# Softmax shifts of an attention taken and sent in two halves of heads

**Profiler page.** How to read it: one execution, slowest core, us unless ns; L and a number is a source line. 1 busy time by engine, 2 the same in 40 slices (tenths; PEclk the granted TensorE clock), 3 DMA queues, 4 the chain that set the end, 5 groups by cost and what they waited for, 6 DMA issues and landing times.

```text
span 1122.4 us, 12816 instructions
## 1 busy us (share of the span) xinstructions
PE 808.8 (72%) x4532; PEld 491.6 (44%) x4582; DVE 698.5 (62%) x1446; ACT 374.5 (33%) x595; POOL 424.7 (38%) x510
## 2 busy tenths in 40 slices
PE   6164883887879968879699688796799549347830
PEld 2132332444424744444257334443387438336720
DVE  6296005587785378976864789666377796532317
ACT  2001851202762223037621230484214312134512
POOL 2000520111771312736712137366310554174756
PEclk9598997899989989999899899998899869757965
DMA  2695115000001310200013100001108100006876
GB/s 74 194 318 195 39 62 134 8 1 5 29 30 59 104 58 11 84 6 29 30 58 106 38 17 15 15 29 46 54 15 332 60 2 28 1 19 148 193 167 207
DMA packets 74663, 84.67 MB, mean 75 GB/s; under 512 B 15301, under 2 KB 59328, under 8 KB 74596
## 3 DMA queue, kind: packets, MB, share of 16 engines
q1 hardware_dynamic: 65544, 75.93, 21.4%
q0 software_dynamic: 8192, 6.74, 3.3%
q10 hardware_dynamic: 864, 1.18, 0.3%
HBM read 42.58 MB, written 42.40 MB: 76 GB/s over the span
## 4 chain that ended last, share of the span: by engine, by line
PE 37%; DVE 30%; POOL 9%; ACT 8%; DMA 6%; issue 6%; SPq 3%; ACTq 1%; POOLq 0%; DVEq 0%
DVE negmax L1105 12%; PE psum L592 7%; PE psum L727 5%; PE psum L602 4%; PE psum L627 3%; ACT probs L856 3%; PE psum L633 3%; POOL probs L971 3%; DVE stB L454 2%; DMA acc_d<-wck,bb 2%; DVE hB L470 2%; PE psum L614 2%; PE psum L707 2%; POOL rsB L954 2%; PE psum L1526 2%
## 5 line engine op out<-in xcount | busy, mean ns | idle before, releaser
L1105 DVE TENSOR_REDUCE negmax<-psum 128x2 f32<-128x256 f32 (+3 forms) x256 | 193.4, 817 | 26.2 <-PE psum L696 24.7
L971 POOL TENSOR_SCALAR_AFFINE_SELECT probs<-probs 128x256 f32<-128x256 f32 x256 | 143.3, 585 | 170.9 <-ACT probs L856 168.2
L856 ACT ACTIVATE probs<-psum 128x1024 f32<-128x1024 f32 x128 | 125.0, 1038 | 219.6 <-PE psum L707 218.9
L694 PE MATMUL psum<-kst,qst 128*128 128x128 bf16 (+3 forms) x489 | 114.0, 302 | 61.3 <-DMA qst<-probs 35.9
L727 PE MATMUL psum<-probs,vaug 128*32 128x512 f32 (+3 forms) x1024 | 87.0, 485 | 27.9 <-POOL probs L971 18.4
L694 PEld LDWEIGHTS psum<-kst,qst 128*128 128x128 bf16 x512 | 50.4, 99 | 122.8 <-issue 54.3
L696 PE MATMUL psum<-causal,identb 128*128 128x128 bf16 x512 | 99.4, 222 | 1.5 <-issue 0.2
L954 POOL TENSOR_TENSOR rsB<-veB,mhalf 128x4 f32<-128x4 f32 (+1 forms) x25 | 21.5, 860 | 186.4 <-DVE veB L465 186.4
L707 PE MATMUL psum<-qst,kst 128*128 128x384 bf16 (+2 forms) x357 | 69.5, 320 | 27.2 <-ACT probs L856 16.2
L727 PEld LDWEIGHTS psum<-probs,vaug 128*32 128x32 f32 x1024 | 33.1, 119 | 80.2 <-issue 54.0
L707 PEld LDWEIGHTS psum<-qst,kst 128*128 128x128 bf16 x384 | 31.3, 102 | 68.0 <-ACT probs L856 26.9
(11 more groups left out here) (384 smaller groups left out, 1602.4 us busy)
## 6 DMA issues: line engine op xcount, KB each, us to landing
heads_d<-hout SPq DMA_DIRECT2D x32, 256.0 KB, 2.0
probs<-in_we SPq DMA_DIRECT2D x18, 384.0 KB, 6.4
acc_d<-x SPq DMA_DIRECT2D x3, 2176.0 KB, 16.7
qst<-probs SPq DMA_DIRECT2D x42, 128.0 KB
slots_d<-x SPq DMA_DIRECT2D x1, 3468.0 KB, 15.6
big<-slots_d SPq DMA_DIRECT2D x32, 96.4 KB, 3.4
kst<-probs SPq DMA_DIRECT2D x42, 64.0 KB
hA<-in_x SPq DMA_DIRECT2D x4, 512.0 KB, 4.7
```

The lines of the kernel that those rows point to most:

```text
L694: pe.matmul(psum[:, to, 0:(i + 1) * P], qst[:, j, i * P:(i + 1) * P], kst[:, par, j // 2, 0:(i + 1) * P], start=True, stop=True)
L856: act.activation(probs[:, at + par, 0:OWN], pflat[:, 1024 * par:1024 * par + OWN], ACT.Exp, scale=SCALE).then_inc(*sc_exp.up(1))
L971: pool.affine_select(out=blocks, in_=blocks, compare_op=ALU.is_ge, fill=0.0, base=0, pattern=[[0, 2], [1, P]], channel_multiplier=-1).then ...
L1105: dve.tensor_reduce(negmax[:, i, 2 * j:2 * j + 2], psum[:, to:to + 2, 0:(i + 1) * P], AX.X, ALU.max, negate=True).then_inc(*mx_rd.up(1))
```

**Starting point.**

| what | before |
|---|---|
| time, median of 3 | 1126.41 us (1122.12 to 1130.23) |
| profiled execution: its time / its span | 1124.12 us / 1122.4 us |
| TensorE, VectorE, ScalarE, GpSimd busy | 72%, 62%, 33%, 38% of the span |
| share of the reductions to `negmax` in the chain of work that ended last | 12% |
| all 256 reductions to `negmax` | 193.4 us, 817 ns mean |
| first attention: reductions, from first start to the transposition | 52.7 to 100.4 us |
| first attention: first shifted scores / last values done | 107.58 us / 158.0 us |
| each of the two operations that split the maxima | 0.29 us |

**Reference program.**

```python
q = apply_rope((x @ Wq.T), cos, sin)      # 32 heads of 8, 8 key/value heads
att = jnp.einsum('bhgtd,bhsd->bhgts', qg, k) * scale
att = jnp.where(causal[None, None, None, :, :], att, -jnp.inf)
att = jax.nn.softmax(att, axis=-1)
out = jnp.einsum('bhgts,bhsd->bhgtd', att, v)
...
x = x + layernorm(attention(layernorm(x)) @ Wo.T)
```

**Patch.** The maxima are kept by halves of heads (16 and 16). In the iterations that also do the third part, the first half is transposed, split and sent at step 36 of the 64, and the second half after the last step; both are received before the pairs that use them (pair 0 and pair 8). In the first attention's iteration (`beside`) only 32 steps run ahead; the second half's maxima are taken one head at a time in two PSUM banks, 18 of 64 ahead of the pairs and 8 in each pair from the first on, and that half is sent from pair 6. The shift is accumulated in `nmsum`, with an addition in place of the first copy. `nmparts` becomes a view of `den`, and the experts' constant -0.5 is the one set at the start.

```diff
-        negmax = sb("negmax", [P, NT, HQ])
-        nmparts = sb("nmparts", [P, 2, P], BF16)
+        negmax = sb("negmax", [P, 2, NT, HQ // 2])
+        nmsum = sb("nmsum", [HQ * NT // 2, 2, P])
...
         den = sb("den", [P, P])[:]
+        nmparts = den.bitcast(BF16).rearrange("p (s t) -> p s t", s=2)
...
+            dve.memset(nmsum[:], 0.0).then_inc(*stacks_set.up(1))
...
+            beside = doA and not doB
+            HALF, SEND = STEPS // 2, STEPS // 2 + 4
+            AHEAD_MAX = 18
+            T1_BANK = 6 if beside else 5
...
-                        sp.wait_ge(*nm_s.to(1))
-                        sp.dma_start(d["negmax"].rearrange("s i h t -> (i h) s t"), nmparts[:]).then_inc(*nm_out.up(16))
-                        sp.wait_ge(*nm_out.to(16))
-                        for par in range(2):
-                            for s in range(2):
-                                row = 64 * par + ROWS + s
-                                src = d["negmax"][s].rearrange("i (j two) t -> two j i t", two=2)[par:par + 1]
-                                sp.dma_start(qst[row:row + 1, :, :].rearrange("p j (i t) -> p j i t", t=P), src)\
-                                    .then_inc(*nm_in.up(16))
-
+                        def maxima(g):
+
+                            sp.wait_ge(*nm_s.to(g + 1))
+                            sp.dma_start(d["negmax"][:, g].rearrange("s i h t -> (i h) s t"), nmparts[0:64])\
+                                .then_inc(*nm_out.up(16))
+                            sp.wait_ge(*nm_out.to(16 * g + 16))
+                            for par in range(2):
+                                for s in range(2):
+                                    row = 64 * par + ROWS + s
+                                    src = d["negmax"][s, g].rearrange("i (j two) t -> two j i t", two=2)[par:par + 1]
+                                    sp.dma_start(qst[row:row + 1, 8 * g:8 * g + 8, :].rearrange("p j (i t) -> p j i t", t=P), src)\
+                                        .then_inc(*nm_in[g].up(16))
+
+                        maxima(0)
+                        if not beside:
+                            maxima(1)
                         for g in range(HKV):
+                            if beside and g == 2:
+                                maxima(1)
                             sp.wait_ge(*pv_rd.to(g + 1))
                             sp.dma_start(d["heads"][g], hout[:, g % 2, :]).then_inc(*ho_out[g % 2].up(16))
...
+                    def turn_maxima(g, to):
+
+                        pe.transpose(psum[0:64, to, 0:P], negmax[:, g].rearrange("p i h -> p (i h)"), ident[:])\
+                            .then_inc(*nm_t.up(1))
+
+                    def one_for_max(n):
+
+                        s, par = HALF + n // 2, n % 2
+                        j, i = s // NT, s % NT
+                        if n >= 2:
+                            pe.wait_ge(*mx_rd.to(HALF + n - 1))
+                        pe.matmul(psum[:, 6 + par, 0:(i + 1) * P], qst[:, j, i * P:(i + 1) * P],
+                                  kst[:, par, j // 2, 0:(i + 1) * P], start=True, stop=True)
+                        pe.matmul(psum[:, 6 + par, i * P:(i + 1) * P], identb[:], causal[:], start=False, stop=True,
+                                  skip_group_check=True).then_inc(*mx_mm.up(1))
+
+                    def some_for_max(first, n):
+                        for i in range(first, min(first + n, 2 * HALF)):
+                            one_for_max(i)
...
+                        if s == SEND:
+                            turn_maxima(0, 0)
+                            pe.wait_ge(*nm_s.to(1))
...
                     def scores(m):
 
+                        begun = AHEAD_MAX + 8 * m
+                        if m in (0, 8):
+                            pe.wait_ge(*nm_in[m // 8].to(64))
...
+                            if beside:
+                                some_for_max(begun + 3 * par, 3)
+                            if beside and m == 6 and par == 0:
+                                pe.wait_ge(*mx_rd.to(3 * HALF))
+                                turn_maxima(1, T1_BANK)
...
+                        if beside:
+                            some_for_max(begun + 6, 2)
...
-                        if g:
-                            pe.wait_ge(*pv_rd.to(g))
+                        pe.wait_ge(*(pv_rd.to(g) if g else nm_s.to(1 if beside else 2)))
...
-                    for s in range(STEPS):
+                    for s in range(HALF if beside else STEPS):
...
-                    if doA:
+                    if beside:
+                        some_for_max(0, 2)
+                        pe.wait_ge(*mx_rd.to(HALF))
+                        turn_maxima(0, 0)
+                        some_for_max(2, AHEAD_MAX - 2)
+                    elif doA:
                         pe.wait_ge(*mx_rd.to(STEPS))
-                        pe.transpose(psum[:, 4, 0:P], negmax[:].rearrange("p i h -> p (i h)"), ident[:]).then_inc(*nm_t.up(1))
+                        turn_maxima(1, T1_BANK)
                     if doB:
                         for i in range(N_DOWN - DOWN_AFTER, N_DOWN):
                             down_product(i)
-                    if doA:
-                        pe.wait_ge(*nm_in.to(64))
...
-                        dve.tensor_reduce(negmax[:, i, 2 * j:2 * j + 2], psum[:, to:to + 2, 0:(i + 1) * P], AX.X,
+                        dve.tensor_reduce(negmax[:, j // 8, i, 2 * (j % 8):2 * (j % 8) + 2], psum[:, to:to + 2, 0:(i + 1) * P], AX.X,
...
+                    def one_maximum(n):
+
+                        s, par = HALF + n // 2, n % 2
+                        j, i = s // NT, s % NT
+                        dve.wait_ge(*mx_mm.to(HALF + n + 1))
+                        h = 2 * (j % 8) + par
+                        dve.tensor_reduce(negmax[:, 1, i, h:h + 1], psum[:, 6 + par, 0:(i + 1) * P], AX.X,
+                                          ALU.max, negate=True).then_inc(*mx_rd.up(1))
+
+                    def send_maxima(g, bank_at):
+
+
+                        rows, so_far = slice(0, 64), nmsum[:, g, :]
+                        if g:
+                            dve.wait_ge(*nm_out.to(16))
+                        else:
+                            dve.wait_ge(*stacks_set.to(0))
+                            for i in range(2):
+                                dve.wait_ge(*nm_in[i].to(0))
+                        dve.wait_ge(*nm_t.to(g + 1))
+                        linkA(dve.tensor_tensor(so_far, so_far, psum[rows, bank_at, 0:P], ALU.add))
+                        linkA(dve.tensor_copy(nmparts[rows, 0, :], so_far))
+                        dve.tensor_tensor(nmparts[rows, 1, :], so_far, nmparts[rows, 0, :], ALU.subtract).then_inc(*nm_s.up(1))
...
-                    for s in range(STEPS):
+                    for s in range(HALF if beside else STEPS):
                         if doA:
                             maximum(s)
+                        if doA and s == SEND - 2:
+                            send_maxima(0, 0)
                         for at, step in ((1, route_root), (5, route_choose), (RANKS, route_slots)) if doC else ():
                             if s == at:
                                 step()
                         if doB and s % 4 == 2 and s // 4 < NI:
                             gate(s // 4)
+                    if beside:
+                        for n in range(2 * HALF):
+                            one_maximum(n)
+                            if n == 1:
+                                send_maxima(0, 0)
                     if doA:
-                        dve.wait_ge(*nm_in.to(0))
-                        dve.wait_ge(*nm_t.to(1))
-                        linkA(dve.tensor_copy(nmparts[:, 0, :], psum[:, 4, 0:P]))
-                        dve.tensor_tensor(nmparts[:, 1, :], psum[:, 4, 0:P], nmparts[:, 0, :], ALU.subtract).then_inc(*nm_s.up(1))
+                        send_maxima(1, T1_BANK)
...
-            pool.memset(mh, -0.5).then_inc(c_mh, 1)
-            pool.wait_ge(c_mh, 1)
```

More of the change, by code:

```diff
@@ L256, in transformer @@
             "ye": Scratch(flat(wck[:])).cut([P, AHEAD, C])[0:CAP],
-            "x6": kept + [x3[:]],
+            "mhalf": mhalf[:], "x6": kept + [x3[:]],
             "we": slots_of, "parts": parts, "norm": Scratch(flat(hBT[:])),
@@ L385, in transformer @@
         nm_t, nm_s = sem("nm_t"), sem("nm_s")
-        nm_out, nm_in = sem("nm_out"), sem("nm_in")
+        nm_out, nm_in = sem("nm_out"), [sem(f"nm_in{g}") for g in range(2)]
         sc_mm, sc_exp, sc_msk = sem("sc_mm"), sem("sc_exp"), sem("sc_msk")
@@ L2199, in experts_and_sum @@
         c_v, c_var, c_rs, c_mr = sem("c_v"), sem("c_var"), sem("c_rs"), sem("c_mr")
-        c_mh, c_norm, c_out = sem("c_mh"), sem("c_norm"), sem("c_out")
+        c_norm, c_out = sem("c_norm"), sem("c_out")
         c_done = [sem("c_done0"), sem("c_done1")]
         small = tiles["norm"]
-        st, mv, ve, rs, mr, mh = (small.cut(shape) for shape in (
```

(6 more changed lines are left out.)

**Effect.** The kernel now needs 1.6% more time.

| | before | after | difference |
|---|---|---|---|
| time, median of 4 | 1124.26 us | 1142.1 us | ratio 1.016, 95% interval 1.0119 to 1.0202 |
| span of the profiled execution | 1122.4 us | 1140.5 us | +18.1 |
| first attention: first shifted scores start, us | 107.58 | 105.21 | -2.4 |
| pairs 0 to 5, from the first scores to the scores of pair 6, us | 16.26 | 31.14 | +14.9 |
| pairs 6 to 15, to the start of the copy of the last values, us | 34.16 | 37.43 | +3.3 |

The kernel became slower by 1.2 to 2.0%. Of the 18.1 us by which the profiled execution grew, 14.9 lie in six pairs of the first attention, those that now carry the second half's maxima.

What follows compares the result with a forecast made beforehand. VectorE's reductions were taken to set the pace in the first attention's pass and be the chain in later passes. Scores 5 us earlier, pairs 7 more, second exchange 2 more, later passes 3 more: +7 on 1126, 1133 us, range 1120 to 1142.

Steps and rivals of the forecast that it cites:

- The first half's maxima are written to DRAM behind the filling of tables there: First attention, before the scores: write near 98.5 us behind the table fill, scores near 103, about 5 us earlier.
- Six pairs take 24 us with 46 single-head reductions in them: First attention, six pairs: 46 reductions need 21 us, VectorE runs dry during the values; 24 us against 17 to 18, 7 more.
- The second half's way out to DRAM and back costs 2 us: First attention: the second half's exchange takes about 7.7 us but is wanted two pairs (6 us) later, 2 us more.
- The later passes lose 3 us: Three later passes: the early send puts three linked VectorE operations, about 1 us, into the reductions; 3 us more in all.
- The other side: First attention: first half's maxima pass the bulk stores, scores start near 86 us, 21 us earlier, total 1117 us; no separate chance.

**Why the prediction was wrong.**

The prediction was 1133 us, 7 us more than the 1126.41 before, and no change beyond 1% as the likeliest; the kernel is slower by 1.6% (1.2 to 2.0%), 1142.1 us. The profiled execution grew by 18.1 us. Of the 11.1 us by which this exceeds the 7, the six pairs that carry moved maxima make 7.9, and the start of the scores 2.6.

The main cause: in the first attention, the maxima of half the heads were taken one head at a time, eight in each of the first pairs of heads, and those six pairs take 31.1 us in place of 16.3. With the first attention put back to maxima ahead of the pairs, and all the rest of the change kept, the loss is gone (ratio to before 1.0001, 0.9972 to 1.0030). Two pairs grew from 5.97 to 11.06 us. With TensorE's added matmuls kept and the reductions left out they take 7.64 us, with TensorE busy all the time. So a third of the growth (1.67 of 5.09 us) is TensorE's own added work, and two thirds (3.42 us) are the reductions and the waits for them: TensorE issues a single-head score only when the reduction two before it has freed its bank, and the pair's own scores stand behind it in the same order. Shorter reductions alone give back 1.60 us of two pairs, shorter single-head scores alone 0.60. What more than two banks, or another order within the pair, would give back was not tried.

By the Trainium skill, page "PSUM — Partial Sum Buffer", section "Engine vs sequencer instructions", matmuls start and complete in program order. The trace agrees: the pair's scores at 115.07 us start only behind a single-head score that had waited 0.35 us for a reduction, and ScalarE, busy for 5.78 of 11.06 us, waited 4.3 us for scores in two pairs, 3.2 of it in one wait while TensorE multiplies with the values.

Step by step:

- **The first half's maxima are written to DRAM behind the filling of tables there, so the shifted scores start near 103 us.** Right in kind: 105.2 us, 2.4 us earlier than before and not 5, as the write landed at 100.9 in place of 98.5. With the fill issued behind the maxima's way out and back, the scores start at 85.7 us, which shows the fill to be the cause. By the Trainium skill, page "DMA: Bandwidth & Descriptors", section "Queues, rings and completion order", each DMA engine takes the descriptors of a ring in order. The trace agrees: the write of the maxima took 11.1 us behind the fill and 2.0 us without it.
- **Six pairs take 24 us with 46 single-head reductions in them, 7 us more than before.** This is the step that failed: they take 31.1 us, 14.9 us more. The reductions themselves were sized well (21 us said, 20.4 us busy), and the base was set a little high (17 to 18 us said, 16.3 measured). What was left out is that TensorE had 40.33 of 50 us busy there, a figure that the prediction had before it, so the matmuls of the moved maxima, 92 in these six pairs, had little room; and that with two banks and one order of issue TensorE and VectorE stop each other at most steps (10 of the 16 single-head scores of two pairs wait for a reduction) and not only during the values. VectorE is idle for 10.7 of the 31.1 us, where the sum had left it 3; only 5.4 of them fall into the values.
- **The second half's way out to DRAM and back costs 2 us.** Nearly right: the scores of pair 8 wait 3.07 us for it, and the ten pairs from pair 6 on take 3.3 us more than before. The forecast had the wait alone; in this trace TensorE's granted clock was 0.73 from 144.6 to 151.0 us, right behind it, and the values there took 3.98 us in place of 2.29.
- **The later passes lose 3 us, as three VectorE operations for the early send stand among their reductions.** Of the right size in the profiled executions: +2.3 us behind the first attention, and in one of the three passes the three operations stand on the chain of work from 261.27 to 262.12 us. It is not settled in the total: the kernel that sends the first half early in every pass, with no maxima beside the pairs, is at 1.0001, within 0.3% either way, while its first attention ends 0.8 us earlier.
- **The other side, 1117 us if the maxima pass the bulk stores of the table fill.** They do not pass them. Its start was priced rightly: with the fill issued behind the maxima, scores start at 85.7 us where 86 was said. But the kernel then takes 1125.4 us (ratio 1.0009, 0.9978 to 1.0041), and its six pairs still take 31.3 us; the same mis-sized term stood in both sums.

So the change saves 2.4 us where it was to save: of the 28 us between the first half's maxima being ready (79.8 us) and the old start of the scores (107.6), 17 are time in which hardly anything is computed, and the work that could have filled them was placed in the pairs. With 50 in place of 18 single-head maxima ahead of the first pair, pairs 0 to 5 take 20.1 us and the ratio falls to 1.0074 (1.0045 to 1.0102).

**What to carry to other kernels.**

Before work is moved beside a stage, look at every engine that the work uses, not only at the one that is idle there: here VectorE had 48 of 50 us free, TensorE not ten, and each moved step needs both. As TensorE did here, an engine that issues in order passes each wait of the inserted work on to all that stands behind it. More buffers for the inserted steps should shorten such waits, which no run here shows. And a small transfer that a stage waits for belongs ahead of bulk transfers on its queue: that alone brought the scores from 105.2 to 85.7 us. Find the idle time that a late transfer leaves before choosing where to put other work: 32 of the maxima cost 1.6 us there and 11.1 in the pairs.

**What the runs showed of the hardware that was not expected.**

While the single-head maxima ran ahead of the pairs, TensorE's granted clock fell to half, 1.2 of 2.4 GHz, though TensorE was busy for much of the time. In the changed kernel (stretch and length in us, busy us of TensorE, its weight loads, VectorE, ScalarE and GpSimd, then granted clock, DMA share and GB/s):

```profile
76.00:78.00 2.00, 0.88 (x9) 0.51 (x8) 2.00 (x3) 0.00 (x0) 0.00 (x0) 1.00 1.12 301
78.00:80.00 2.00, 0.74 (x5) 0.34 (x5) 1.83 (x7) 0.00 (x0) 0.00 (x0) 1.00 1.09 307
80.00:82.00 2.00, 1.53 (x7) 0.56 (x8) 1.50 (x5) 0.00 (x0) 0.00 (x0) 0.76 1.08 289
82.00:84.00 2.00, 1.54 (x8) 0.41 (x6) 1.71 (x4) 0.00 (x0) 0.00 (x0) 0.50 1.09 353
```

A 128x512 score took 0.61 us there and 0.39 us at the full clock. With 50 single-head maxima ahead of the pairs in place of 18 the clock stays at half:

```profile
88.00:104.00 16.00, 13.96 (x57) 3.71 (x57) 12.86 (x29) 0.00 (x0) 0.00 (x0) 0.50 0.76 268
```

TensorE is at these maxima until 106.6 us, and the scores start at 106.85 us; how much of that the clock makes was not tried. From 76 to 100 us the kernel before kept the full clock, with reductions of two heads each; from 76 to 80 us, where the changed kernel's TensorE was busy for 1.62 of 4 us just before the clock fell, it was busy for 2.33. In that time the changed kernel's TensorE had waited 1.55 us for the last reduction of the first half and 0.94 us for a reduction behind the sending of that half; what of this brought the clock down was not tried.

The same wait did not always cost clock. In the changed kernel the scores of pair 8 waited 3.07 us for their rows, and the granted clock was 0.73 from 144.6 to 151.0 us, right behind it; with the table fill behind the first half's maxima they waited 3.06 us, and from 125.25 to 133 us the clock stayed at 1.00.
